# Routed experts as 32 fixed and 32 overflow pairs of tiles in a two-round transformer kernel

**Profile.** How to read it: one execution, slowest core, us unless ns; L and a number is a source line. 1 busy time by engine, 2 the same in 40 slices (tenths; PEclk the granted TensorE clock), 3 DMA queues, 4 the chain that set the end, 5 groups by cost and what they waited for, 6 DMA issues and landing times.

```text
span 1394.1 us, 27767 instructions
## 1 busy us (share of the span) xinstructions
PE 1046.7 (75%) x7412; PEld 794.5 (57%) x7412; DVE 821.1 (59%) x2455; ACT 535.4 (38%) x1363; POOL 567.4 (41%) x622
## 2 busy tenths in 40 slices
PE   4985999855998888885475799975799888888300
PEld 3763777644886666664354455464587666666200
DVE  4867777478454555544467799658744555555333
ACT  2542555421114455542233388723011555454100
POOL 3002222113773344444786333221675344343475
PEclk9996999956999999997677699975799999999555
DMA  5576999101425888884485668000322788787343
GB/s 202 87 126 98 203 210 259 49 1 49 138 100 184 254 277 265 275 266 147 111 204 127 91 95 122 14 0 1 121 102 94 236 267 276 244 277 251 117 128 117
DMA packets 126392, 215.62 MB, mean 155 GB/s; under 512 B 18800, under 2 KB 97136, under 8 KB 123248
## 3 DMA queue, kind: packets, MB, share of 16 engines
q1 hardware_dynamic: 91680, 110.55, 33.0%
q0 software_dynamic: 32768, 100.70, 22.4%
q10 hardware_dynamic: 1872, 3.47, 0.7%
HBM read 132.86 MB, written 81.79 MB: 154 GB/s over the span
## 4 chain that ended last, share of the span: by engine, by line
PE 22%; DMA 10%; DVE 7%; issue 6%; POOL 5%; ACT 1%; DVEq 1%; POOLq 0%; ACTq 0%
DMA arena<-xd 6%; POOL big L478 4%; PE ps L723 4%; DMA big<-yd,slot 3%; PE ps L589 3%; PE ps L756 2%; PE ps L558 2%; PE ps L574 2%; PE ps L748 2%; PE ps L734 2%; PE ps L770 2%; DVE X L989 1%; DVE tmp L1095 1%; PE ps L667 1%; PE ps L600 1%
## 5 line engine op out<-in xcount | busy, mean ns | idle before, releaser
L454 POOL DMA_DIRECT2D yd<-arena x128 | 92.1, 719 | 254.6 <-DVE arena L1307 253.6
L782 ACT ACTIVATE tmp<-ps 128x256 f32<-128x256 f32 (+1 forms) x328 | 127.4, 389 | 130.7 <-PE ps L748 106.1
L1290 DVE SCALAR_TENSOR_TENSOR tmp<-tmp,ps 128x64 f32<-128x64 f32 x256 | 56.6, 221 | 201.2 <-ACT tmp L936 201.2
L748 PE MATMUL ps<-ident,arena 128*128 128x128 f32 x512 | 116.0, 310 | 69.1 <-DMA arena<-xd 65.5
L756 PE MATMUL ps<-arena,tmp 128*128 128x128 f32 x1024 | 166.4, 287 | 0.0
L869 ACT ACTIVATE tmp<-ps 128x384 f32<-128x384 f32 (+1 forms) x256 | 135.6, 543 | 72.8 <-PE ps L577 46.8
L442 POOL DMA_INDIRECT xd<-big,slot x128 | 125.9, 984 | 67.4 <-issue 38.4
L478 POOL DMA_INDIRECT big<-yd,slot x128 | 132.4, 1035 | 43.1 <-issue 24.9
L756 PEld LDWEIGHTS ps<-arena,tmp 128*128 128x128 f32 x1024 | 143.2, 202 | 1.9 <-issue 0.4
L401 POOL COPY arena<-negmax 24x2048 bf16<-24x2048 bf16 x32 | 60.5, 1892 | 176.0 <-ACT negmax L782 176.0
L770 PE MATMUL ps<-arena,tmp 64*128 64x128 f32 x1024 | 131.1, 334 | 0.0
(11 more groups left out here) (152 smaller groups left out, 2106.0 us busy)
## 6 DMA issues: line engine op xcount, KB each, us to landing
arena<-in_we SPq DMA_DIRECT2D x256, 192.0 KB, 3.7
arena<-xd POOLq DMA_DIRECT2D x128, 256.0 KB, 4.6
yd<-arena POOLq DMA_DIRECT2D x128, 256.0 KB, 3.8
arena<-parts SPq DMA_DIRECT2D x192, 128.0 KB, 5.8
xd<-zero SPq DMA_DIRECT2D x8, 2048.0 KB, 14.2
parts<-arena SPq DMA_DIRECT2D x128, 96.0 KB
X<-in_x SPq DMA_DIRECT2D x4, 512.0 KB, 5.9
xd<-big,slot POOLq DMA_INDIRECT x128, 2.4
```

Source lines behind the costliest of these rows:

```text
L454: pool.dma_start(yd[bass.ds(q * 2 * P, 2 * P), :].rearrange("(t p) d -> p t d", p=P), ypair[i]).then_inc(y_out[i].sem, 16)
L748: mm = pe.transpose(ps[0][:, c * P:(c + 1) * P], xpair[i // 2][:, i % 2, c * P:(c + 1) * P], ident[:, :])
L782: return act.activation(dst, src, ACT.Copy)
```

**Old kernel.**

| | us |
|---|---|
| median of 3 runs (1390.2 to 1397.8) | 1393.1 |
| the profiled execution | 1395.8 |
| its span, first to last instruction | 1394.1 |
| routed experts, round 0, first transpose (426.36) to first gather (652.42) | 226.1 |
| routed experts, round 1 (1077.05 to 1306.91) | 229.9 |

**Task.**

```python
logits = flat @ router_w
scores = softmax(logits)
_, topk_idx = top_k(logits + router_bias, 4)          # of 64 experts
comb = topk scores / their sum, scattered to (n, 64)
g = silu(einsum('nd,edf->nef', flat, wg))             # flat: 2048 x 256, wg: 64 x 256 x 64
u = einsum('nd,edf->nef', flat, wu)
routed = einsum('ne,nef,efd->nd', comb, g * u, wd)    # wd: 64 x 64 x 256
shared = silu(flat @ swg) * (flat @ swu) @ swd        # both shared experts
x = x + routed + shared
```

**Change tried.**

`xd` and `yd` keep 128 tiles, but tile e of the first 64 now belongs to expert e: 32 fixed pairs, experts 2m and 2m+1. What an expert has beyond 128 rows goes to the other 64 tiles, 32 overflow pairs, filled from the front; `te` holds 64 where such a tile is empty. The loop is written out over 64 pairs, a fixed one and an overflow one in turn.

Fixed weights lie in a ring of 16 pairs in the arena, four groups of which are loaded right after attention and the later four during the loop. Overflow weights and rows have rings of four. Transfers of an overflow pair carry a condition on its entry of `te`; the engines' work on it stays. SyncE stores the fixed results, GpSimd loads all rows and stores the overflow results. On TensorE the weights are now held: gate and up of the two experts stand in the two halves of the array's columns, and 128 rows of each stream through, so that h comes out transposed and needs no transpose of its own; down streams 256 columns. The slot computation has to split each rank into home tile or overflow tile. `sth`, `sg`, `ypair` and others move to `tmp`; rows and overflow weights move to a new buffer `spill`, cleared at the start; `yd` is cleared once.

```diff
-GRING, ERING = 2 * TB * K, 8
+GRING = 2 * TB * K
+PAIRS = NTILE // 2
+FIXED = PAIRS // 2
+RING, XRING, FRING, GROUP = 4, 4, 16, 4
...
+        def rows_of(table, s):
+            first_row = (s // 2 if s % 2 == 0 else FIXED + s // 2) * 2 * P
+            return table[first_row:first_row + 2 * P, :].rearrange("(t p) d -> p t d", p=P)
...
+                def load_fixed(g):
+                    i, e0 = g % (FRING // GROUP), 2 * GROUP * g
+                    gu = arena[:, 2048 * i:2048 * i + 2048].rearrange("p (e n) -> p e n", e=2 * GROUP)
+                    dn = arena[:, 8192 + 1024 * i:9216 + 1024 * i].rearrange("p (m a n) -> p m a n", m=GROUP, a=2)
+                    sp.dma_start(gu, t["we"][e0:e0 + 2 * GROUP, :, 0:4 * FF].rearrange("e p n -> p e n")).then_inc(fixed_in[i].sem, 16)
+                    down = t["we"][e0:e0 + 2 * GROUP, :, 4 * FF:].rearrange("(m t) (a f) n -> t a f m n", t=2, a=2)
+                    for half in range(2):
+                        for a in range(2):
+                            sp.dma_start(dn[FF * half:FF * half + FF, :, a, :], down[half, a]).then_inc(fixed_in[i].sem, 16)
...
+                        ev = sp.value_load(te[0:1, 2 * m + half:2 * m + half + 1], min_val=0, max_val=E)
+                        w = t["we"][bass.ds(ev & (E - 1), 1)].rearrange("e p n -> (e p) n")
+                        sp.dma_start(over_gu[i][:, half, :], w[:, 0:4 * FF], cond=ev < E).then_inc(over_in[i].sem, 16)
+                        sp.dma_start(over_d[i][FF * half:FF * half + FF].rearrange("f (a n) -> f a n", a=2),
+                                     w[:, 4 * FF:].rearrange("(a f) n -> f a n", a=2), cond=ev < E).then_inc(over_in[i].sem, 16)
...
+                for m in range(FIXED):
+                    s = 2 * m
+                    sp.wait_ge(*ya_ready(r, s + 1))
+                    sp.wait_ge(*yv_ready(r, s + 1))
+                    sp.dma_start(rows_of(yd, s), ypair[s % XRING]).then_inc(y_out[s % XRING].sem, 16)
+                    if m % GROUP == GROUP - 1 and m + FRING < FIXED:
+                        load_fixed((m + 1 + FRING) // GROUP - 1)
+                    if m + RING < FIXED:
+                        sp.wait_ge(*ed_done(r, s + 2))
+                        load_over(m + RING)
...
+                for s in range(PAIRS):
+                    if s + XRING < PAIRS:
+                        pool.wait_ge(*eT_done(r, s + 1))
+                        load_rows(s + XRING)
+                    if s >= 3 and s % 2 == 0:
+                        store_over(s - 3)
...
+                    for part in range(2):
                         for c in range(KC):
...
+                            for tt in range(2):
+                                mm = pe.matmul(ps[2 + j % 2][FF * tt:FF * tt + FF, part * P:(part + 1) * P],
+                                               w[:, tt, c * 2 * FF + part * FF:c * 2 * FF + part * FF + FF],
+                                               xdt[j % 2][:, c, tt * P:(tt + 1) * P], start=(c == 0), stop=(c == KC - 1))
+                    mm.then_inc(egu_done.sem, 1)
...
+                    for tt in range(2):
+                        mm = pe.matmul(down_bank(j, tt)[:, 0:D], eh[j % 3][FF * tt:FF * tt + FF, :], w[FF * tt:FF * tt + FF, :],
+                                       start=True, stop=True)
...
+                for s in range(PAIRS + 3):
+                    if s < PAIRS:
+                        turn_rows(s)
+                    if 3 <= s:
+                        down(s - 3)
+                    if 1 <= s <= PAIRS:
+                        gate_up(s - 1)
...
+            dve.memset(spill[:, :], 0.0).then_inc(setup_done.sem, 1)
```

More of the change, by code:

```diff
@@ L130, in build @@
         cload = arena[:, 0:5 * P]
[L131 to L136, removed]
+        fixed_gu = [arena[:, 512 * i:512 * i + 512].rearrange("p (t n) -> p t n", t=2) for i in range(FRING)]
+        fixed_d = [arena[:, 8192 + 256 * i:8448 + 256 * i] for i in range(FRING)]
+        spill = sb("spill", [P, 5120])
+        over_gu = [spill[:, 512 * i:512 * i + 512].rearrange("p (t n) -> p t n", t=2) for i in range(RING)]
+        over_d = [spill[:, 2048 + 256 * i:2304 + 256 * i] for i in range(RING)]
+        xpair = [spill[:, 3072 + 512 * i:3584 + 512 * i].rearrange("p (t d) -> p t d", t=2) for i in range(XRING)]
         gring = [big[:, NT * D + D * i:NT * D + D * (i + 1)] for i in range(GRING)]
@@ new lines, in load_over @@
+                def load_over(m):
+                    i = m % RING
+                    for half in range(2):
+                        ev = sp.value_load(te[0:1, 2 * m + half:2 * m + half + 1], min_val=0, max_val=E)
[3 more added lines that the diff above has]
+                                     w[:, 4 * FF:].rearrange("(a f) n -> f a n", a=2), cond=ev < E).then_inc(over_in[i].sem, 16)
@@ new lines, in _ @@
+                sp.wait_ge(*te_ready(r, 1))
+                for m in range(RING):
+                    load_over(m)
+                for m in range(FIXED):
[8 more added lines that the diff above has]
+                        load_over(m + RING)
@@ new lines, in _ @@
+                for s in range(XRING):
+                    load_rows(s)
+                for s in range(PAIRS):
[4 more added lines that the diff above has]
+                        store_over(s - 3)
+                store_over(PAIRS - 3)
+                store_over(PAIRS - 1)
+                for i in range(XRING):
+                    pool.wait_ge(*y_out[i](r, 16 * PAIRS // XRING))
@@ new lines, in down @@
+                def down(j):
+                    m = j // 2
+                    w = fixed_d[m % FRING] if j % 2 == 0 else over_d[m % RING]
+                    pe.wait_ge(*eh_ready(r, j + 1))
+                    pe.wait_ge(*ya_ready(r, j - 1))
+                    pe.wait_ge(*yv_ready(r, j - 1))
+                    for tt in range(2):
+                        mm = pe.matmul(down_bank(j, tt)[:, 0:D], eh[j % 3][FF * tt:FF * tt + FF, :], w[FF * tt:FF * tt + FF, :],
+                                       start=True, stop=True)
+                    mm.then_inc(ed_done.sem, 1)
@@ L1297, in expert_step @@
+                        dve.scalar_tensor_tensor(out=eh[j % 3], in0=eg[j % 2], scalar=0.5, in1=bank[:, P:2 * P],
                                                  op0=ALU.mult, op1=ALU.mult).then_inc(eh_ready.sem, 1)
[L1298 to L1302 removed]
```

229 lines of the change are left out of this document (106 added, 123 removed).

**Forecast.** The routed-expert stage had TensorE and DMA near their limits, TensorE waiting for rows; changed, heavy steps are bound by DMA, light ones by TensorE. 1395.8 - 111 + 16 = 1301, against the median 1298 us; 8-in-10 range 1255 to 1364.

**Outcome.** The kernel now needs 6.5% less time.

The changed kernel takes **1300.2 us** (median; 1295.4 to 1305.9) against 1390.5 before: ratio 0.9346, 95% interval 0.9313 to 0.9378. The forecast was 1298, faster. Its profiled execution took 1304.3 us, its span is 1302.6, 91.5 less than before.

A forecast was written before the change was run, and what follows sets the result against it.

The forecast's parts named there:

- Light steps, bound by TensorE: Routed experts, steps 34 to 63, where only every second moves data: TensorE takes 2.15 us per step, 64.5 us.
- Column groups overlap: Gate and up on TensorE: records on different column halves run two at a time, 1.0 us per group instead of 1.88.
- Heavy steps, bound by DMA at 27.6 MB: Routed experts, steps 0 to 33, where every step moves data: DMA bytes set the time, 100 us, 2.94 per step.
- the rival for a slower kernel: Rival 3: small packets and weight bursts on SyncE's queue slow the heavy half to 184 us; 1465 us, chance 0.08.
- The sign in the profile that I had set: First half of the routed-expert stage: a DMA share over 0.9 with TensorE waiting for rows.
- 512-byte packets at 46 ns: Down-weight loads: a 512-byte packet costs as much as a 1 KB one, so 3.3 MB take 18 us.
- The skipped transfers: Routed experts: 15 of 32 overflow pairs per round are skipped on the DMA side, leaving light steps to TensorE.
- rival 2: Routed experts: skipped transfers cost as much as real ones, 50.9 MB, stage 192 us; 1337 us, chance 0.10.
- Rival 3's rate: Heavy half of the routed experts: DMA sinks to what the 512-byte rows reach, about 150 GB/s; chance 0.08.
- Slot computation, +8 per round: VectorE, ahead of the shared experts: ten more small operations per quarter, unhidden, 8 us per round, +16 us.
- The memset at nothing: Kernel start: clearing the spill buffer delays the first statistics, at most 0.7 us staying; counted at nothing.
- The tail: Routed experts after step 63: two short TensorE steps, an eviction, the last store and its wait, some 8 us.

The follow-up runs named there:

- e2: Changed kernel with the sixteen gate-and-up records issued as eight for one column half, then eight for the other, instead of alternating: 1333.5 us, ratio 0.9585 to before.
- e10: Changed kernel with SyncE reading each expert number three times instead of once, four more reads per turn: 1404.6 us, ratio 1.0117 to before.
- e9: Changed kernel with ScalarE instead of SyncE issuing the later fixed weights, one DMA per step, same bytes: 1272.6 us, ratio 0.9169 to before.
- e6: Changed kernel with down weights read in 1 KB rows from their own input, two DMAs per fixed group instead of four: 1291.4 us, ratio 0.9302 to before.
- e1: Changed kernel with the condition taken off all overflow transfers, so empty pairs are moved too: 1310.7 us, ratio 0.9411 to before.
- e7: Changed kernel with the slots of quarters 1 to 3 computed together, after quarter 0 alone: 1293.5 us, ratio 0.9311 to before.
- e4: Changed kernel with later fixed weights loaded one pair after each fixed store instead of four pairs after every fourth: 1322.7 us, ratio 0.9496 to before.

**Why the prediction was right in its number, and where it was wrong.**

**Time and sign: right**, 1298 against 1300. The sum was 111 us saved and 16 added; measured 107.0 and 15.5.

**Light steps, bound by TensorE: right in the mechanism, 4% short.** 2.245 us in place of 2.15, the excess in the transposes (0.59 for 0.5), not in the column groups (1.02 for 1.0). 30 steps, from 535.45 to 602.78 us, took 67.3 for 64.5. The 146 GB/s were forecast as 146 to 150.

**Column groups overlap: right**, and e2 adds the condition. The Trainium skill ("TensorE: Matmul & The Clock Gate", Part 3, The mechanism) lists a weight load as overlapping running matmuls only where its row group differs (it names a load into the background weight buffer as well); by that list the sixteen loads stand in line, 1.76 us or more with the records of the earlier trace rows. The trace disagrees with the list, 1.02 us, as long as neighbours use different column halves; with neighbours on the same half (e2, 1.52) it comes nearer.

**Heavy steps, bound by DMA at 27.6 MB: the number right, the step wrong.** The 34 steps took 100.8 us (434.66 to 535.45) where 100 was forecast, but not for the reason given. The step that failed is "heavy steps, bound by DMA": the changed kernel's first half is paced by SyncE's stream of issues and table reads, 13 turns in 86.7 us. That is shown by e10 (no byte more, 29 us more in the turns) and e9 (SyncE relieved, turns of 72.3 us at 310 GB/s, where these 24.4 MB would take 79). The bytes were the limit behind it, some 8 us lower by that estimate. I had named SyncE's queue only in the rival for a slower kernel, as a matter of small packets and bursts, and costed GpSimd's issues but not SyncE's. That the two sums agree is chance. The sign in the profile that I had set, a DMA share over 0.9 with TensorE waiting for rows, came as 0.87 over the half and 0.92 in the turns, with most of the waiting for overflow weights: a full set of DMA engines alone does not tell the two limits apart.

Besides, TensorE loses more than it waits. After some stalls its records run at half speed:
```profile
496.05 1.11 PE L793 MATMUL ps<-ident,spill 128*128 128x128 f32 x4 [4.04 <-DMA spill<-xd]
497.09 1.23 PE L822 MATMUL ps<-arena,tmp 64*128 64x256 f32 x4
498.25 1.97 PE L810 MATMUL ps<-tmp,arena 128*64 128x128 f32 x16
```
The step after that 4 us wait takes 4.1 us instead of 2.25. Its granted clock is 0.50, the lower of the two levels (1.2 and 2.4 GHz); before the wait it was 1.00:
```profile
490.00:492.00 2.00, 2.00 (x24) 1.27 (x22) 0.91 (x3) 0.96 (x3) 1.43 (x3) 1.00 0.98 312
496.05:500.10 4.05, 4.05 (x24) 2.79 (x24) 0.00 (x0) 0.60 (x1) 0.71 (x1) 0.50 1.07 316
```
Of the 24 us that the stage stands above TensorE's 150, the waits are 19. The other 5 are such steps: in the 34 heavy steps TensorE is busy 81.4 us, where 34 x 2.245 make 76.3.

**512-byte packets at 46 ns: mis-sized.** The 18 us for 3.3 MB would be some 13 at the 32 ns estimated from e6. The Trainium skill ("DMA: Bandwidth & Descriptors", Specifications) puts line rate at 512 bytes, which by e6's 49 ns for 1 KB would be 25 ns: the estimate lies nearer to the page than to my price.

**The skipped transfers: right that they cost almost nothing, but rival 2 (1337) overpriced them.** With everything moved e1 takes 1310.7. Its stages ran at the rate that I had put there (276 and 272 GB/s), but in 182 and 184 us, not 192: these include the tail, whose 8 us I had added on top of the bytes.

**Rival 3's rate: low by its own rows.** The earlier trace rows give 2.06 MB in 30 us at a share of 0.419, 164 GB/s at full share, where I wrote about 150. The changed kernel's first half moves 266.

**Slot computation, +8 per round: nearly right**, 6.9. A quarter takes 4.49 us (332.04 to 336.53) for 2.93 before (333.05 to 335.98), 1.56 more where 2.1 was forecast. Operations that do not depend on each other start 0.09 us apart and not 0.21 (L1293 and L1294 below); I had allowed for that too little. The restart of the shared experts waits for VectorE as before; that e7 brings it forward speaks for the path.
```profile
332.04 1.43 DVE L1285 TENSOR_TENSOR tmp<-oh,tmp 128x256 f32<-128x256 bf16 x4
...
335.25 0.17 DVE L1293 CAST tmp<-tmp 128x16 f32<-128x16 int32 x1
335.34 0.17 DVE L1294 CAST tmp<-tmp 128x16 f32<-128x16 int32 x1
...
336.53 1.43 DVE L1285 TENSOR_TENSOR tmp<-oh,tmp 128x256 f32<-128x256 bf16 x4
...
354.30 3.51 PE L770 MATMUL ps<-big,swg 128*128 128x256 f32 x8 [3.00 <-DVE tmp L1338]
```

**The memset at nothing: off by a little.** It runs to 6.72 us and the first statistics start at 6.64 instead of 5.22, 1.4 us where at most 0.7 was allowed:
```profile
2.39 4.33 DVE L1000 MEMSET spill<- 128x5120 f32 x1 [1.01 <-issue]
6.64 0.42 DVE L1006 BATCH_NORM_STATS2 stats<-X 128x6 f32<-128x256 f32 x1
```

**The tail: 6.5 us for 8** (602.78 to 609.27). The scatter stayed covered, as forecast: GpSimd's first row load stands at 421.7, 13 us ahead of the first transposes.

**What to carry to other kernels.**

Cost the issuing engine like any other: for each queue, count the DMAs and the table reads per step and multiply them by the durations of their rows; busy time does not show them, and an issuer that never waits while others wait for its transfers is the first suspect. Before a stage's bytes are named as its limit, look at the engine that issues them: here both limits lay some 8 us apart in 87, with the DMA engines 92% busy, and only runs that changed one of them told which came first. When such a limit is lifted, the next (here the bytes, 99% busy) takes back part of the gain, so test fixes together and not only alone.

**What the runs showed that I had not expected.**

A transfer's issue on SyncE takes 0.34 us for 128 KB in 1 KB rows and 0.61 for 64 KB in 512-byte pieces: it is not set by bytes. Nor is it fixed: the four down-weight DMAs of a group took 5.36 us at 459 us and 2.96 at 538, in the light half, but 3.0 to 4.0 in round 0 of e1, with the DMA engines 97% busy in the turns; what makes the difference no run here shows. A read of the expert table costs SyncE about 0.7 us (the ordinary turns of e10); the Trainium skill ("DMA: Bandwidth & Descriptors", Latency and other measured facts) gives some 600 ns as the floor of such a load, which agrees. A transfer that its condition skips takes its issuer 0.04 us on GpSimd and 0.08 to 0.18 on SyncE, but the read ahead of it is paid for empty pairs as well. And the finer schedule of e4, meant to smooth the traffic, cost 22 us, because every DMA more is paid at its issuer.
